# State space stage: rows of B by way of DRAM, a third bank of decay factors, own banks for the first group

## The diff under test

The first group's chain gets a bank for each product (`HEAD_BANK`) and semaphores of its own, its steps are reordered (`m2` and `m3` ahead of the convolutions), and for all groups the projections to step sizes and to B and C become one product of 96 rows. ScalarE copies the B and C rows to SBUF (`raw_bc`), and SyncE stores the 16 rows of B in DRAM and loads each one back, spread over all 128 partitions, into one of four buffers; the products that spread B and ScalarE's copies of them are gone. The bank freed is the third bank of decay factors, used in rotation. In the first group VectorE does the two additions and the two products behind the softplus, in one instruction each, and GpSimd did them before. `u` has three buffers in place of two.

```diff
+HEAD_BANK = {"ln": 7, "m0": 5, "m1": 6, "m2": 2, "m3": 3, "cv0": 5, "cv1": 6, "db": 7, "d0": 2, "d1": 3}
...
-        u_b, res_b, delta_b, du_b = (room.pair(2 * GT) for _ in range(4))
+        u_t = room.take(3 * 2 * GT)
+        u_b = lambda g: u_t[:, (g % 3) * 2 * GT:(g % 3 + 1) * 2 * GT]
+        res_b, delta_b, du_b = (room.pair(2 * GT) for _ in range(3))
...
-        bs = room.pair(GT)
+        bs_t = room.take(4 * GT)
+        bs = lambda m: bs_t[:, (m % 4) * GT:(m % 4 + 1) * GT]
+        b_in = [s[f"b_in{i}"] for i in range(4)]
...
-        at, cbank, bbank, acc = (lambda c: e.bank(c)), (lambda m: e.bank(2 + m % 2)), e.bank(4), (lambda c: e.bank(5 + c))
+        bank = lambda step, g: misc if g else e.bank(HEAD_BANK[step])
+        at, cbank, acc = (lambda i: e.bank((0, 1, 4)[i % 3])), (lambda m: e.bank(2 + m % 2)), (lambda c: e.bank(5 + c))
...
+        @block.sync
+        def _(sp):
+            def store(g):
+                if g == 0:
+                    sp.wait_ge(s["raw_done"], 1)
+                else:
+                    sp.wait_ge(s["misc_cp"], use["db", g] + 1)
+                sp.dma_start(e.b_rows[g * N:(g + 1) * N, :], raw_bc[0:N, :]).then_inc(s["b_out"], 16)
+
+            store(0)
+            for m in range(M):
+                g, k = m // N, m % N
+                if k == 0:
+                    sp.wait_ge(s["b_out"], 16 * (g + 1))
+                if k == 14 and g + 1 < NG:
+                    store(g + 1)
+                if m >= 4:
+                    sp.wait_ge(s["bu_done"], 2 * (m - 3))
+                sp.dma_start(bs(m), e.b_rows[m:m + 1, :].rearrange("b k -> (b k)").partition_broadcast(P)
+                             ).then_inc(b_in[m % 4], 16)
...
-            def projected(step, g):
-                k, lo, p0 = {"dt": (64, 0, 0), "bc": (32, 64, 64)}[step]
-                take(step, g)
+            def projected(g):
+                out = take("db", g)
                 pe.wait_ge(s["u_done"], 2 * (g + 1))
                 for c in range(2):
-                    ins = pe.matmul(misc[p0:p0 + k, :], W("w_x")[:, c * 96 + lo:c * 96 + lo + k], u(g, c),
-                                    start=(c == 0), stop=(c == 1))
-                ins.then_inc(s["misc_mm"], 1)
+                    ins = pe.matmul(out[0:96, :], W("w_x")[:, c * 96:(c + 1) * 96], u(g, c), start=(c == 0), stop=(c == 1))
+                ins.then_inc(told(g), 1)
...
-            def b_row(m):
-                if m < M:
-                    pe.wait_ge(s["bc_parts"], m // N + 1)
-                    if m >= 1:
-                        pe.wait_ge(s["b_cp"], m)
-                    row_of(bbank, m // N, m % N).then_inc(s["b_mm"], 1)
...
+            def copy_bc(g):
+                if g >= 1:
+                    a.wait_ge(s["b_out"], 16 * g)
+                    a.wait_ge(s["low_done"], g)
+                a.activation(raw_bc, bank("db", g)[64:96, :], ACT.Copy).then_inc(s["misc_cp"] if g else s["raw_done"], 1)
...
-            def copy_b(m):
-                if m < M:
-                    a.wait_ge(s["b_mm"], m + 1)
-                    if m >= 2:
-                        a.wait_ge(s["bu_done"], 2 * (m - 1))
-                    a.activation(bs(m), bbank, ACT.Copy).then_inc(s["b_cp"], 1)
...
             def decay(m, c):
                 if m < M:
                     g, k = m // N, m % N
-                    if m >= 1:
-                        a.wait_ge(s["hs_done"], 2 * (m - 1) + c + 1)
+                    i = 2 * m + c
+                    if i >= 3:
+                        a.wait_ge(s["hs_done"], i - 2)
...
-                    a.activation(tiles(at(c), NB)[:, :, 1:S], tiles(delta(g, c), NB)[:, :, 1:S], ACT.Exp,
+                    a.activation(tiles(at(i), NB)[:, :, 1:S], tiles(delta(g, c), NB)[:, :, 1:S], ACT.Exp,
                                  scale=e.aneg[:, c * N + k:c * N + k + 1]).then_inc(s["a_done"], 1)
...
-            for step in ("cv0", "cv1", "m2", "m3"):
+            for step in ("m2", "m3"):
                 raw(step, 0)
-            silus(0)
+            silu_res(0)
+            for step in ("cv0", "cv1"):
+                raw(step, 0)
+            silu_u(0)
...
@@ gpsimd
-                    q.wait_ge(s["b_cp"], m + 1)
+                    q.wait_ge(b_in[m % 4], 16 * (m // 4 + 1))
...
@@ vector
-                v.tensor_tensor(rest, misc[64:96, :], bcp(g)[0:32, :], ALU.subtract).then_inc(s["misc_cp"], 1)
+                v.tensor_tensor(rest, raw_bc, bcp(g)[0:32, :], ALU.subtract).then_inc(s["low_done"], 1)
+
+            def first_step_size():
+                v.wait_ge(s["relu_done"], 2)
+                v.wait_ge(s["sp_done"], 1)
+                v.tensor_tensor(delta_b(0), delta_b(0), du_b(0), ALU.add).then_inc(s["dl_done"], 2)
+                v.wait_ge(s["dl_done"], 2)
+                v.wait_ge(s["u_done"], 2)
+                v.tensor_tensor(du_b(0), delta_b(0), u_b(0), ALU.mult).then_inc(s["du_done"], 2)
```

More of the change, by code:

```diff
@@ L2375, in _ @@
             mlp_out(NG - 1)
+HEAD = {step: i for i, step in enumerate("ln m0 m1 m2 m3 cv0 cv1 db d0 d1".split())}
+HEAD_BANK = {"ln": 7, "m0": 5, "m1": 6, "m2": 2, "m3": 3, "cv0": 5, "cv1": 6, "db": 7, "d0": 2, "d1": 3}
 def ssm_order():
     use = {}
-    for step, g in [(x, 0) for x in "ln m0 m1 cv0 cv1 m2 m3 dt bc d0 d1".split()] + [(x, 1) for x in "ln m0 m1".split()]:
-        use[step, g] = len(use)
+    for step in "ln m0 m1".split():
+        use[step, 1] = len(use)
     for g in range(NG):
@@ L2390, in ssm_order @@
         if g + 1 < NG:
-            for step in "dt bc d0 d1".split():
+            for step in "db d0 d1".split():
                 use[step, g + 1] = len(use)
@@ L2421, in state_space @@
         dts, rest = small[0:64, :], small[64:96, :]
+        raw_bc = room.take(GT)[64:96, :]
         bcp = lambda g: e.bcp[:, (g % 2) * GT:(g % 2 + 1) * GT]
         misc = e.bank(7)
-        at, cbank, bbank, acc = (lambda c: e.bank(c)), (lambda m: e.bank(2 + m % 2)), e.bank(4), (lambda c: e.bank(5 + c))
+        bank = lambda step, g: misc if g else e.bank(HEAD_BANK[step])
+        at, cbank, acc = (lambda i: e.bank((0, 1, 4)[i % 3])), (lambda m: e.bank(2 + m % 2)), (lambda c: e.bank(5 + c))
         ln = PipedNorm(e, s, room, e.X, lambda g: xn, 1e-5)
         nb = room.pair(NT)
+        @block.sync
[17 more added lines that the diff above has]
+                             ).then_inc(b_in[m % 4], 16)
         @block.tensor
@@ L2430, in take, with copied, told @@
             def take(step, g):
+                if g == 0:
+                    return e.bank(HEAD_BANK[step])
                 if use[step, g] >= 1:
                     pe.wait_ge(s["misc_cp"], use[step, g])
+                else:
+                    pe.wait_ge(s["h_cp"], HEAD["d1"] + 1)
+                return misc
+            def copied(step, g):
+                if g == 0:
+                    pe.wait_ge(s["h_cp"], HEAD[step] + 1)
+                else:
+                    pe.wait_ge(s["misc_cp"], use[step, g] + 1)
+            def told(g):
+                return s["misc_mm"] if g else s["h_mm"]
             def turn(g):
-                take("ln", g)
+                out = take("ln", g)
                 for j in range(NT):
                     pe.wait_ge(s["ln_xn"], NT * g + j + 1)
-                    ins = pe.transpose(misc[:, j * P:(j + 1) * P], xn[:, j * D:(j + 1) * D], e.ident)
-                ins.then_inc(s["misc_mm"], 1)
+                    ins = pe.transpose(out[:, j * P:(j + 1) * P], xn[:, j * D:(j + 1) * D], e.ident)
+                ins.then_inc(told(g), 1)
             def channels(step, g):
                 m = int(step[1])
-                take(step, g)
-                pe.wait_ge(s["misc_cp"], use["ln", g] + 1)
-                pe.matmul(misc, W("w_in")[:, m * P:(m + 1) * P], xnT, start=True, stop=True).then_inc(s["misc_mm"], 1)
+                out = take(step, g)
+                copied("ln", g)
+                pe.matmul(out, W("w_in")[:, m * P:(m + 1) * P], xnT, start=True, stop=True).then_inc(told(g), 1)
             def convolve(c, g, which):
+                out = e.bank(HEAD_BANK[("cv0", "cv1")[c]]) if g == 0 else misc
                 if which[0] == 0:
                     take(("cv0", "cv1")[c], g)
-                    pe.wait_ge(s["misc_cp"], use[("m0", "m1")[c], g] + 1)
+                    copied(("m0", "m1")[c], g)
                     if g == 0:
@@ L2453, in convolve @@
                 for i in which:
-                    ins = pe.matmul(tiles(misc, NB), taps(c, i), xp(c)[:, :, i:i + S],
+                    ins = pe.matmul(tiles(out, NB), taps(c, i), xp(c)[:, :, i:i + S],
                                     start=(i == 0), stop=(i == 3))
                 if which[-1] == 3:
-                    ins.then_inc(s["misc_mm"], 1)
-            def projected(step, g):
-                k, lo, p0 = {"dt": (64, 0, 0), "bc": (32, 64, 64)}[step]
-                take(step, g)
+                    ins.then_inc(told(g), 1)
+            def projected(g):
```

(105 more changed lines are left out.)

10 lines of the change are left out of this document (4 added, 6 removed).

## The computation

```python
def _L2_attn_ref(x, w_in, b_in, w_conv, b_conv, w_x, w_dt, A_log, D, w_out):
    DIN, N, DTR, TW = 256, 16, 64, 4
    xr = x @ w_in + b_in
    xc, res = jnp.split(xr, 2, axis=-1)
    u = jax.nn.silu(_causal_conv(xc, w_conv, b_conv))      # 4 taps over time
    A = -jnp.exp(A_log)
    dt, B, C = jnp.split(u @ w_x, [DTR, DTR + N], axis=-1)
    delta = jax.nn.softplus(dt @ w_dt)
    deltaA = jnp.exp(delta[..., None] * A)
    deltaBu = delta[..., None] * B[:, :, None, :] * u[..., None]
    # over time: h = a * h + bu, from zero, for each of 256 channels and 16 states
    hs = scan(deltaA, deltaBu)
    y = jnp.einsum('bldn,bln->bld', hs, C) + u * D
    return y * jax.nn.silu(res) @ w_out

x = x + _L2_attn_ref(_layernorm(x, axis=-1), ...)
```

## The kernel as it stood

| | us |
|---|---|
| median of 3 runs | 3289.49 (3286.75 to 3298.82) |
| the profiled execution's own time | 3295.62 |
| its span | 3293.5 |
| VectorE busy in the span | 1917.9 (58%) |
| TensorE busy in the span | 2701.6 (82%) |
| ScalarE busy in the span | 1340.7 (41%) |
| GpSimd busy in the span | 1435.1 (44%) |
| mean granted TensorE clock | 0.902 |

### Its profile

How to read it: one execution, slowest core, us unless ns; L and a number is a source line. 1 busy time by engine, 2 the same in 40 slices (tenths; PEclk the granted TensorE clock), 3 DMA queues, 4 the chain that set the end, 5 groups by cost and what they waited for, 6 DMA issues and landing times. The chain is left out here.

```text
span 3293.5 us, 73003 instructions
## 1 busy us (share of the span) xinstructions
PE 2701.6 (82%) x28239; PEld 1891.7 (57%) x28239; DVE 1917.9 (58%) x4178; ACT 1340.7 (41%) x2280; POOL 1435.1 (44%) x1577
## 2 busy tenths in 40 slices
PE   7989849979999898875888887876769999982494
PEld 4655539967777566561333332443548888872493
DVE  4757752147776566432988989446647656544123
ACT  3533434411111143223777676432225666640253
POOL 5646532231221363452778877434542112115555
PEclk9979959989999898896999999987789999995697
DMA  7000016500000100150000000000000000001375
GB/s 241 2 1 1 2 55 175 171 19 3 3 2 2 45 15 5 53 166 29 1 1 0 1 1 1 1 1 1 2 4 12 6 5 8 2 2 53 109 230 155
DMA packets 98054, 130.52 MB, mean 40 GB/s; under 512 B 31088, under 2 KB 76528, under 8 KB 97264
## 3 DMA queue, kind: packets, MB, share of 16 engines
q1 hardware_dynamic: 82768, 109.30, 11.1%
q0 software_dynamic: 7168, 14.78, 1.3%
q10 hardware_dynamic: 7776, 1.77, 0.3%
HBM read 103.64 MB, written 25.35 MB: 39 GB/s over the span
## 5 line engine op out<-in xcount | busy, mean ns | idle before, releaser
L674 POOL TENSOR_SCALAR arena<-arena 128x4 f32<-128x4 f32 x120 | 27.5, 229 | 944.1 <-DVE arena L666 693.2
L2701 POOL TENSOR_TENSOR arena<-arena 128x512 f32<-128x512 f32 x256 | 318.9, 1272 | 107.4 <-ACT arena L2628 104.1
L2787 DVE TENSOR_TENSOR_SCAN arena<-ps,arena 128x512 f32<-128x512 f32 x256 | 311.8, 1218 | 64.4 <-ACT ps L2639 46.3
L2503 PE MATMUL ps<-arena,const_w 128*128 128x512 f32 x512 | 271.3, 615 | 12.6 <-DVE arena L2795 11.5
L163 PEld LDWEIGHTS ps<-L_attn_w,arena 128*128 128x128 f32 x1984 | 240.5, 193 | 59.2 <-issue 38.6
L163 PE MATMUL ps<-L_attn_w,arena 128*128 128x128 f32 x1984 | 257.8, 281 | 11.9 <-ACT arena L2586 4.7
L2639 ACT ACTIVATE ps<-arena,aneg 128x504 f32<-128x504 f32 x256 | 174.2, 681 | 75.8 <-DVE arena L2787 75.5
L1827 PE MATMUL ps<-arena,L_attn_w 128*128 128x512 f32 x384 | 184.2, 616 | 0.9 <-ACT arena L755 0.9
L1895 ACT ACTIVATE arena<-ps,L_attn_w 128x512 f32<-128x512 f32 x64 | 44.0, 687 | 332.3 <-PE ps L1827 332.3
L2795 DVE TENSOR_TENSOR arena<-arena,ps 128x512 f32<-128x512 f32 x256 | 169.3, 662 | 0.0
L435 ACT ACTIVATE arena<-ps 128x1024 f32<-128x1024 f32 x96 | 98.3, 1024 | 151.5 <-PE ps L337 151.5
(11 more groups left out here) (458 smaller groups left out, 6553.5 us busy)
## 6 DMA issues: line engine op xcount, KB each, us to landing
arena<-zone_w SPq DMA_DIRECT2D x54, 512.0 KB
arena<-pair_w SPq DMA_DIRECT2D x40, 578.0 KB
arena<-rt SPq DMA_DIRECT2D x24, 384.0 KB
pair_in<-pair_free SPq DMA_DIRECT2D x1, 5200.0 KB, 39.3
arena<-pair_in SPq DMA_DIRECT2D x40, 130.0 KB
arena<-ctx SPq DMA_DIRECT2D x16, 256.0 KB, 4.1
arena<-pair_out SPq DMA_DIRECT2D x16, 256.0 KB, 5.1
arena<-arena SPq DMA_DIRECT2D x108, 32.0 KB, 2.3
```

The source lines that it names most:

```text
L2503: pe.matmul(acc(c), e.ident, hc(m, c), start=(k == 0), stop=(k == N - 1)).then_inc(s["acc_mm"], 1)
L2701: q.tensor_tensor(bu(m, c), du(g, c), bs(m), ALU.mult).then_inc(s["bu_done"], 1)
L2787: v.tensor_tensor_scan(hs(m, c), at(c), bu(m, c), 0.0, ALU.mult, ALU.add).then_inc(s["hs_done"], 1)
```

## On the chip

The kernel now needs 1.1% less time.

The kernel after takes 3255.4 us (median of 4 runs, 3251.34 to 3257.66), the kernel before 3288.12 us beside it; the recorded ratio is 0.9885 with a 95% interval of 0.9871 to 0.9898, so the kernel is faster by about 1%. The recorded ratios are not the quotients of the two medians (here 3255.4 / 3288.12 = 0.9900) and differ from them by up to 0.0015, some 5 us; effects of a few microseconds are therefore read from the profiles. The profiled execution took 3257.66 us, its span is 3255.9 us where that of before was 3293.5.

The account below looks back on a forecast made before the run. The prediction took VectorE to set the loop's pace, with a 49.6 us chain before it in which VectorE idles. It took 10 us off the head and 36 off the loop: 3289.5 to about 3243 us, range 3230 to 3264.

Parts of the forecast that it names:

- The view behind it: State space loop: VectorE sets the pace, its own work stays, so the loop cannot give more than 48 us.
- The sum: Whole kernel: 3289.5 less 10 in the head and 36 in the loop, about 3243 us.
- 36 us for the third bank and the removed copies of B: Loop: 36 of the 46.3 us that VectorE waits for decay factors were expected back.
- The step that failed: Loop: each decay factor gets one scan and one product more, about 1.9 us, against a mean wait of 1.65 us.
- The forecast took off 10 us: Head, the chain before the first scan, 49.6 us long: 10 us off by three savings of 4, 2.5 and 3.5 us.
- seams: Head: products waiting for the previous copy in the shared bank, 0.78 us each; own banks remove about 5, 4 us.
- projection: Head: the separate B/C projection pass, 1.90 us, goes with its seam, 2.5 us off.
- VectorE's operations: Head's end: additions and products behind the softplus move from GpSimd to VectorE, some 3.5 us off.
- The spread loads hide: Loop: the broadcast of B should hide; a like transfer lands in 3.3 us, four buffers leave over 10 us.
- The forecast's strongest rival: Loop: TensorE's lower clock doubles 615 ns accumulations, passing VectorE by 1.0 us in 64 steps: about 3307 us; slower 0.03.

## Afterwards

### Why the prediction was right, and where its sum was not

**The direction and the time.** 3243 us was forecast with a range of 3230 to 3264, and 3255.4 us was measured, at a ratio of 0.9885 (0.9871 to 0.9898): faster, beyond the noise. The view behind it held: VectorE sets the pace of the state space loop, only its idle time can be won, and its work stayed (465 and 464 us busy before and after). That the time fell inside the range is in part luck. The sum had no term for the third buffer of `u`, and the kernel after without that buffer took 3268.4 us, outside the range. What the sum had for the loop, 36 us for the third bank and the removed copies of B, measured about 4.

**Main cause.** In the profiles 35.7 us left the stage: 13.7 from the first group's chain, 22.0 from the loop. The largest single part is one that neither the change's short title nor the forecast names, the third buffer of `u` (the main input of the state space block, made by a silu). With it alone, the kernel before took 3279.3 instead of 3291.0 us (ratio 0.9956), and with it taken out of the kernel after, 3268.4 instead of 3255.4 us; the loops differ by 12.3 and 13.6 us. With two buffers the silu of one group waits for the output product of an earlier group (2.21 us), in the middle of ScalarE's longest burst, and VectorE's stall behind the burst is 3.59 us instead of 1.40, six times. The second part is the first group's own banks: with all of that chain in one bank again the kernel took 3263.9 us, 8.5 more.

**The loop was mis-sized, and put on the wrong part.** The forecast was 36 us from the third bank of decay factors and the removed copies; the loop gave 22.0. The step that failed was that the third bank gives each factor about 1.9 us of lead, and that this covers VectorE's mean wait of 1.65 us for a factor. The kernel after with two banks took 3254.35 us against 3255.4: the bank gave nothing. The mean hid where the waits lay: of the 46.3 us before, 38 were two stalls in each group (3.6 and 1.94 us), behind bursts in which ScalarE does softplus or silus, and such a burst starts when TensorE delivers its product, not when a bank comes free. A further bank let ScalarE reach that product sooner and wait for it there: its waits for banks were 136.1 us with two banks and 60.9 with three, its waits for TensorE's products 54 and 133, VectorE's waits for it 29.7 and 28.7. The freed ScalarE time, 73.6 us of copies, was worth 4 us: with a copy in each step put back the kernel took 3259.3 us, its loop 4.3 us more. Together, in the loop's own time: third buffer 13.6 (12.3 in the kernel before), copies 4.3, and 3.2 for VectorE's subtraction of the high part of B and C, which no longer waits for ScalarE (from the traces alone): 21.1 of the 22.0 us. TensorE's lighter load was not taken out alone; a comparison of two loops leaves about 2 us for it and for the third bank beside the copies.

**What the loop kept.** 30 us of VectorE's time in it are still idle. In a kernel that leaves out the silus and the logarithm, with functions in their place that had no table load, the loop was 20.2 us shorter in one run; the stalls of 1.40 and 1.46 us in each group, behind the bursts with these loads, are two thirds of what stayed. Another 5.88 us are one stall at the loop's start (4.23 in the kernel before, so the change made it 1.65 us longer), where ScalarE goes through the second group's normalization and first channels, with TensorE at half clock, before it writes the factors of the second step. That was only read from the trace; the order was not tried.

**The head was under-sized.** The head is the first group's chain. The forecast took off 10 us, by seams (the waits of a product for the copy of the one before it in the shared bank), projection and VectorE's operations. Measured were 13.7, and 8.2 of them are own banks, which had been put at 4. The missing term is the clock. With one bank, in the kernel before and in the kernel after with one bank put back, TensorE stood at its lower level, 1.2 GHz (granted 0.50), for the first 14 us; with own banks it was busy 12.9 of 14.1 us and granted 0.70. The first convolution took 6.73 us before, 5.49 with one bank put back and 3.60 with own banks. VectorE's part was 2.2 us by the timelines (6.3 to 4.1), not 3.5. Like heads differ by up to 3.7 us between profiles (49.6 and 52.3 before, 32.2 to 35.9 after), so these shares are no finer than that.

**The transfers.** The spread loads hide, as expected: they landed in 3.0 to 3.8 us, median 3.1, with four buffers and a step of about 3.9 us, and no engine was seen to wait for one.

**The other side.** The forecast's strongest rival was a TensorE that drops to its lower clock once the products for B are gone. It did not come: in the loop its granted clock was 0.96 (0.98 before) with 407 instead of 442 us busy.

### What to carry to other kernels

A mean wait says little of what one buffer more is worth: here it promised 36 us with the removed copies, and the buffer brought nothing. List the stalls in order of time, look at what the late engine was doing in the microseconds before each, and ask what started that burst; more slack helps only if the slack was what delayed it. In an engine that works in order, a wait for a buffer inside a long burst can cost its full length (here 2.21 us of waiting, 2.19 us of stall), so a third buffer there can be worth more (12 to 14 us here) than taking out 128 short instructions elsewhere (4 us). And a chain of products that shares one bank may pay twice, as here: at each seam, 0.78 us, and by a clock that stayed at the lower level for 14 us.

### What the runs showed of the hardware

- ScalarE loads a table four times in each group of the loop, 1283 ns each: for the silus, back for the decay factors, for the logarithm, and back again. In the head the exponential of the softplus, its logarithm and the decay exponential each had a load of its own. The Trainium skill, "ScalarE: Activation LUTs", section "Table sets: the hidden batching unit", says that a logarithm and an exponential can share one set, so that one load serves both; here the trace disagrees, since the loads stand between them. The same page's section "What ACT_TABLE_LOAD costs" gives about 1283 ns for the load itself, which the trace confirms, and adds a drain of about 1380 ns for a switch. No such gap shows here: the silu behind the load at 1624.95 us began at 1626.24, 1.29 us after the load's start, and the copy ahead of the load had ended 0.02 us before.
- 128 spread loads of 256 KB each, at 67 GB/s over the loop, did not slow VectorE: a scan took 1214 to 1223 ns on average in the six profiles with them and 1218 in the two without.
- TensorE's granted clock in the first group's chain differed between profiles of kernels with the same chain: 0.61 over the last 21.7 us of it in one and 0.78 over the last 18.6 us in another, with 35.9 and 32.2 us for the whole chain.
